# The sixth unit of odd heads: seeded by ScalarE in place of TensorE transposes and a VectorE addition

### What does this kernel compute?

```python
# x: (2708, 128), adj: (2708, 2708), Wq, Wk, Wv: (1024, 128), Wo: (128, 1024); n, d = x.shape; h = 8
q = (x @ Wq.T).reshape(d, n, h)
k = (x @ Wk.T).reshape(d, n, h)
v = (x @ Wv.T).reshape(d, n, h)
a = jnp.einsum('dnh,dmh->dnm', q, k) * d ** (-0.5)
a = a + adj + adj
a = jax.nn.softmax(a, axis=2)
out = jnp.einsum('dnm,dmh->dnh', a, v).reshape(n, h * d)
x = _layernorm(x + out @ Wo.T)
```

### What does the change do?

In odd heads the unit u = 5 is handled like the units with even u: ScalarE seeds it right after the exponential of unit 3, and TensorE adds two logit matmuls; the bare logits, the transposes (four in MAIN, three in REST) and VectorE's addition of that unit are left out there. Even heads keep them. The turned adjacency gets an eighteenth tile in SBUF, for which one of two buffers of GpSimd's sums is given up, and the tables of a block are loaded by as many transfers as before, one of them with two tiles in place of one.

```diff
@@
+        EITHER = 5
@@
-        def is_seeded(u):
-
-            return u % 2 == 0
+        def is_seeded(j, u):
+
+            return u % 2 == 0 or (j == 1 and u == EITHER)
+
+        def seeds_until(j, u):
+
+            return 6 * j + sum(is_seeded(j, x) for x in range(u + 1))
+
+        def plains_until(j, u):
+
+            return 5 * j + sum(not is_seeded(j, x) for x in range(u + 1))
@@ load_tables (SP)
+                    elif u % 2 == 0 or u == EITHER:
+                        sp.dma_start(adj_turned[:, seed_at(u):seed_at(u) + 2, 0:kind.w],
+                                     adj_t[c * P:(c + 2) * P, bass.ds(first.n0, kind.w)]
@@ unit (PE)
-                if is_seeded(u):
-                    pe.wait_ge(seeded, 6 * turn + u // 2 + 1)
+                if is_seeded(s.j, u):
+                    pe.wait_ge(seeded, seeds_until(turn, u))
+                    if u == EITHER:
+                        pe.sem_inc(exp_done[1 - s.j], -UNITS)
@@ two_heads (ACT)
-                        if not is_seeded(u):
-                            act.wait_ge(added, 5 * turn + u // 2 + 1)
+                        if not is_seeded(s.j, u):
+                            act.wait_ge(added, plains_until(turn, u))
                         act.activation(probs[:, u, :, 0:w], psS[:, slot:slot + 2, 0:w], ACT.Exp, scale=2.0)\
                             .then_inc(exp_done[s.j], 1)
-                        if u in (0, 2, 4, 6, 8):
+                        if u + 2 < UNITS and is_seeded(s.j, u + 2):
                             act.wait_ge(exp_done[s.j], u + 1)
                             seed(s, u + 2)
@@ fold_sums (POOL)
-                    moved_sums = moved[0:HD + 1, g % 2, 0:w]
+                    moved_sums = moved[0:HD + 1, 0:w]
@@ two_heads (DVE)
-                    adds = {u: max(0, spread(len(jobs), u) - 1) for u in range(1, UNITS, 2)}
+                    adds = {u: max(0, spread(len(jobs), u) - 1) for u in range(UNITS) if not is_seeded(s.j, u)}
```

More of the change, by code:

```diff
@@ L136, in program @@
         hn = work[:, 2 * NPAD:3 * NPAD].rearrange("p (t f) -> p t f", f=P)
-        SIZES = [("rows", BT * N), ("turned", 17 * BW), ("natural", BT * 5 * P), ("probs", UNITS * 1024),
+        SIZES = [("rows", BT * N), ("turned", 18 * BW), ("natural", BT * 5 * P), ("probs", UNITS * 1024),
                  ("junk", 4 * CW), ("k_max", N), ("k_exp", NPAD), ("q_max", BW), ("q_exp", BW),
-                 ("v_raw", 2 * T * HD), ("v_pad", 2 * T * 32), ("sums", 2 * BW), ("moved", 2 * BW)]
+                 ("v_raw", 2 * T * HD), ("v_pad", 2 * T * 32), ("sums", 2 * BW), ("moved", BW)]
         at, spot = 0, {}
@@ L146, in program @@
         adj_rows = spot["rows"].rearrange("p (t n) -> p t n", t=BT)
-        adj_turned = spot["turned"].rearrange("p (c n) -> p c n", c=17)
+        adj_turned = spot["turned"].rearrange("p (c n) -> p c n", c=18)
         adj_natural = spot["natural"].rearrange("p (t e m) -> p t e m", t=BT, e=5)
@@ L157, in program @@
         obuf = [spot["sums"][:, j * BW:(j + 1) * BW] for j in range(2)]
-        moved = spot["moved"].rearrange("p (i n) -> p i n", i=2)
+        moved = spot["moved"]
         KQ = 9 * HD
@@ L323, in pair @@
             return 2 * ((u + j) % 2)
-        def is_seeded(u):
-            return u % 2 == 0
+        def is_seeded(j, u):
[4 more added lines that the diff above has]
+            return 5 * j + sum(not is_seeded(j, x) for x in range(u + 1))
         def seed_at(u):
-            return 3 * (u // 2)
+            return 3 * (u // 2) + (2 if u == EITHER else 1 if u > EITHER else 0)
         def add_at(u):
-            return 3 * (u // 2) + 2
+            return 3 * (u // 2) + 2 + (1 if u >= EITHER else 0)
         def chunks_of(s):
@@ L497, in load_tables @@
                 kind = first.kind
[L498 to L501, removed]
-                                     .rearrange("(c p) n -> p c n", p=P)).then_inc(tables_in, 16)
[L503 to L507, removed]
-                                     .rearrange("(t p) m -> p t m", p=kind.rt)).then_inc(tables_in, 16)
[L509 to L513, removed]
@@ new lines, in load_tables @@
+                for u in range(UNITS):
+                    c = 2 * u
+                    if u == UNITS - 1:
+                        sp.dma_start(adj_turned[:, seed_at(u), 0:kind.w], adj_t[c * P:(c + 1) * P, bass.ds(first.n0, kind.w)])\
+                            .then_inc(tables_in, 16)
+                        sp.dma_start(adj_turned[0:TAIL, seed_at(u) + 1, 0:kind.w],
+                                     adj_t[(c + 1) * P:N, bass.ds(first.n0, kind.w)]).then_inc(tables_in, 16)
+                    elif u % 2 == 0 or u == EITHER:
+                        sp.dma_start(adj_turned[:, seed_at(u):seed_at(u) + 2, 0:kind.w],
+                                     adj_t[c * P:(c + 2) * P, bass.ds(first.n0, kind.w)]
+                                     .rearrange("(c p) n -> p c n", p=P)).then_inc(tables_in, 16)
+                    else:
+                        sp.dma_start(adj_turned[:, add_at(u), 0:kind.w],
+                                     adj_t[(c + 1) * P:(c + 2) * P, bass.ds(first.n0, kind.w)]).then_inc(tables_in, 16)
+                    if u % 2:
+                        sp.dma_start(adj_natural[0:kind.rt, 0:kind.nt, u // 2, :],
+                                     adj[bass.ds(first.n0, kind.w), c * P:(c + 1) * P]
+                                     .rearrange("(t p) m -> p t m", p=kind.rt)).then_inc(tables_in, 16)
@@ L881, in two_heads @@
                     pe.sem_inc(taken, -freed[0])
-                pe.sem_inc(seeded, -12)
+                pe.sem_inc(seeded, -seeds_until(1, UNITS - 1))
                 pe.sem_inc(v_padded, -2)
@@ L1094, in two_heads @@
                 act.sem_inc(logits, -2 * UNITS)
-                act.sem_inc(added, -10)
+                act.sem_inc(added, -plains_until(1, UNITS - 1))
                 act.sem_inc(pv_rounds, -2 * ROUNDS)
@@ L1170, in _ @@
             cleared_parts = clear(spot["v_pad"], 0.0)
-            cleared_parts = clear(adj_turned[:, 16, :], 0.0)
+            cleared_parts = clear(adj_turned[:, 17, :], 0.0)
             cleared_parts = clear(part_max[:, :, :, :], 0.0)
@@ L1402, in add @@
                 bank, w = pair(s.j, u) + 1, s.kind.w
-                dve.wait_ge(plain, 5 * turn + u // 2 + 1)
+                dve.wait_ge(plain, plains_until(turn, u))
                 dve.tensor_tensor(psS[:, bank, 0:w], psS[:, bank, 0:w], adj_turned[:, add_at(u), 0:w], ALU.add)\
@@ L1444, in two_heads @@
                     dve.sem_inc(parted, -made)
-                dve.sem_inc(plain, -10)
+                dve.sem_inc(plain, -plains_until(1, UNITS - 1))
                 if after:
```

### What does the profiler show before the change?

One profiled execution on the slowest core, in us unless ns is written; L12 is line 12 of the kernel. 1 busy time (PEld: TensorE's weight loads), 2 busy tenths in 40 slices (PEclk: granted clock), 3 DMA queues, 4 the chain that ended last, 5 costly groups with the idle time before them and its releaser, 6 DMA issues. The chain is left out here.

```text
span 14415.0 us, 290060 instructions
## 1 busy us (share of the span) xinstructions
PE 13611.5 (94%) x87478; PEld 5757.4 (40%) x87478; DVE 12612.7 (87%) x39755; ACT 12348.9 (86%) x14253; POOL 4823.7 (33%) x9237
## 2 busy tenths in 40 slices
PE   5779999999999999999999899999999999999998
PEld 3323333333333333333333333333334444444445
DVE  3779999998999998899999899999979999699995
ACT  1469999998999998899999899999979999699994
POOL 0013333333333333333333333333333333233331
PEclk8889999999999999999999999999989999799999
DMA  7263233333222222222222222222223333233334
GB/s 271 88 163 61 60 60 62 60 60 82 58 55 55 57 56 68 68 57 56 55 56 58 80 55 58 55 55 58 55 71 74 76 75 74 73 75 75 74 74 143
DMA packets 1250310, 1069.79 MB, mean 74 GB/s; under 512 B 854241, under 2 KB 1082609, under 8 KB 1242086
## 3 DMA queue, kind: packets, MB, share of 16 engines
q1 hardware_dynamic: 1250210, 1068.58, 29.0%
HBM read 974.25 MB, written 105.40 MB: 75 GB/s over the span
## 5 line engine op out<-in xcount | busy, mean ns | idle before, releaser
L1387 DVE CUSTOM_DVE_ANT_0 arena<-psP,arena 128x452 f32<-128x452 f32 (+3 forms) x16896 | 9967.5, 621 | 1201.2 <-PE psP L796 1048.8
L1082 ACT ACTIVATE arena<-psS 128x1024 f32<-128x1024 f32 (+1 forms) x8448 | 7649.8, 915 | 1013.0 <-PE psS L801 770.7
L796 PE MATMUL psP<-arena 72*128 72x452 bf16 (+1 forms) x16893 | 5560.1, 364 | 297.9 <-DVE part_max L1387 284.0
L801 PE MATMUL psS<-arena 75*128 75x512 bf16 (+1 forms) x16896 | 5310.6, 359 | 150.9 <-ACT psS L1060 91.4
L1060 ACT ACTIVATE psS<-arena 128x1024 f32<-128x1024 f32 (+1 forms) x4608 | 4272.2, 927 | 295.3 <-DMA arena<-adj_t 149.2
L833 PE MATMUL psO<-arena 128*32 128x512 f32 (+4 forms) x36864 | 4201.8, 528 | 0.4 <-ACT arena L1082 0.4
L796 PEld LDWEIGHTS psP<-arena 72*128 72x128 bf16 (+1 forms) x16893 | 1754.1, 106 | 4535.9 <-DVE part_max L1387 3400.8
L1207 POOL TENSOR_TENSOR arena<-arena 9x512 f32<-9x512 f32 (+1 forms) x2304 | 2621.9, 1138 | 184.7
L1404 DVE TENSOR_TENSOR psS<-psS,arena 128x512 f32<-128x512 f32 (+1 forms) x3840 | 2425.4, 632 | 97.4 <-PE psS L801 97.0
L801 PEld LDWEIGHTS psS<-arena 75*128 75x128 bf16 x16896 | 1649.6, 100 | 1240.5 <-ACT psS L1060 487.7
L823 PE MATMUL psS<-ident,arena 128*128 128x128 f32 (+1 forms) x14080 | 2135.1, 270 | 0.0
(11 more groups left out here) (130 smaller groups left out, 3005.6 us busy)
## 6 DMA issues: line engine op xcount, KB each, us to landing
arena<-k_parts SPq DMA_DIRECT2D x1536, 380.8 KB
arena<-q_parts SPq DMA_DIRECT2D x3072, 24.0 KB
arena<-v_tiles SPq DMA_DIRECT2D x768, 88.0 KB, 3.0
arena<-in_adj SPq DMA_DIRECT2D x20, 2708.0 KB, 12.4
arena<-in_adj SPq DMA_DIRECT2D x38, 1354.0 KB, 8.7
adj_t<-arena SPq DMA_DIRECT2D x105, 256.0 KB, 2.0
arena<-q_parts SPq DMA_DIRECT2D x1536, 15.5 KB
arena<-adj_t SPq DMA_DIRECT2D x15, 1536.0 KB
```

The lines of the kernel that those rows point to most:

```text
L796: pe.matmul(psP[0:r, c % 3, 0:w], q_max[s.j][0:KQ, t * P:t * P + r], k_max[s.j][0:KQ, cc * CW:cc * CW + w], start=True, stop=True).then_in ...
L801: return pe.matmul(psS[:, pair(s.j, u) + x, 0:kind.w].rearrange("p (t n) -> p t n", t=kind.nt), k_exp[s.j][0:KQ + 3, c * P:(c + 1) * P], q ...
L1082: act.activation(probs[:, u, :, 0:w], psS[:, slot:slot + 2, 0:w], ACT.Exp, scale=2.0)\
L1387: dve.tensor_tensor_reduce(junk[0:r, c % 3, 0:w], psP[0:r, c % 3, 0:w], adj_rows[0:r, t, cc * CW:cc * CW + w], 1.0, LOWEST, ALU.add, ALU.m ...
```

### What were the times without the change?

| what | before |
|---|---|
| time, median of 3 runs | 14429.65 us (14407.41 to 14430.19) |
| profiled execution, its own time | 14416.82 us |
| span of the profile | 14415.0 us |
| TensorE (PE) busy, from 1900 to 10700 us, in MAIN | 8480.97 of 8800 us |
| ScalarE (ACT) busy there | 8029.28 us |
| VectorE (DVE) busy there | 7924.45 us |
| PE busy, from 10700 to 14140 us, in REST | 3358.84 of 3440 us |
| ACT busy there | 3039.72 us |
| DVE busy there | 3130.83 us |
| from one odd head's copy of its sums (L1070) to the next odd head's, in MAIN | 5000.34 to 5037.68 us |

### What happened to the run time?

Run time went up by 1.2%.

The changed kernel took 14562.75 us (median of 4 runs, 14541.39 to 14665.95) against 14418.53 us before (median of 4 runs, 14388.63 to 14430.19): the ratio is 1.0115, with a 95% interval of 1.0078 to 1.0152. The change made the kernel slower by about 1%. The profiled execution took 14561.96 us with a span of 14560.2 us, 145 us more than the span before.

What follows compares the result with a forecast made beforehand. The prediction took TensorE to bound the attention. Losses of 77 us in MAIN and 0 to 10 us in REST stood behind a forecast of 14500 us, slower by 0.5%, with a range of 14370 to 14565 us.

Steps and rivals of the forecast that it cites:

- TensorE sets the pace: Attention: TensorE was said to bound it, busy 96% of MAIN and 98% of REST, against ScalarE's 91% and 88%.
- the seed comes too late: Sixth unit, odd MAIN heads: seed forecast to run 4.80 to 5.83, TensorE there at 5.07, waiting about 0.8 us to save 0.44.
- the delay is not taken back: Odd MAIN heads behind the sixth unit: TensorE was said to have no spare time to recover its 0.3 to 0.37 us.
- 256 pairs times 0.3 us are 77 us: MAIN: forecast total loss, with TensorE 0.3 us late in each of 256 head pairs.
- 0.3 to 0.37 us: Odd MAIN heads: how late TensorE was forecast to go on after the sixth unit's wait, less the 0.44 us saved.
- The REST term: REST, sixth unit: wait 0.2 us, save about 0.28, lose as little again at unit 6; nothing to 10 us in 128 pairs.

### Why the prediction had the right cause and half the size

The main cause of the measured outcome: in odd heads of MAIN TensorE now stands 0.88 us at the sixth unit (u = 5), because ScalarE cannot have the new seed, its copy of the adjacency into PSUM, ready any sooner, and the seed saves TensorE only 0.45 us of work there. An odd MAIN head became 0.43 us longer (18.36 to 18.79 us), which in 256 heads is 110 us; an odd REST head became 0.12 us longer, 15 us in 128 heads. Together they are 125 of the 145 us between the two profiled spans; the medians of the runs differ by 144 us.

- That TensorE sets the pace was right. With the seed left out, and with it the adjacency of that unit, everything else as in the change, a pair of MAIN heads took 36.93 us in place of 37.36 before, and the kernel 14305.15 us, a ratio of 0.9914 to the time before (0.9885 to 0.9943). So in MAIN all that the change takes from TensorE comes back as time when it need not wait.
- That the seed comes too late was right, and it is the place that costs, not the amount of ScalarE's work. The same change in even heads, where ScalarE had 0.39 us of idle time ahead of the next exponential in the trace before, lost about half as much: ratio 1.0047 (1.0029 to 1.0064), 37.57 us a pair against 37.80 with the change in odd heads. Half the seed, which shortens the wait to 0.46 us, gave the time of before: 1.0006 (0.9986 to 1.0027).
- That the delay is not taken back was right too. From the sixth unit on, TensorE stayed 0.43 us late to the end of the odd head. The tempting answer, that only the standing still at this unit costs, does not hold: when TensorE did 1.0 us of other work in this place, it waited at the seventh unit in its turn, and a pair still took 37.65 us. ScalarE runs without a gap from the exponential of the second unit to that of the sixth.
- The step that failed is the size of a term of the sum, the loss of a MAIN pair: "256 pairs times 0.3 us are 77 us". It was 0.43 us in an odd head, and 110 us. The prediction put the wait at about 0.8 us, ended it with the seed's own end, and then entered the lower end of its 0.3 to 0.37 us. In the trace the wait was 0.88 us, as TensorE began 0.14 us after the seed's end. Of this, 0.05 us is the step from one engine to the other, and the rest a semaphore decrement that the changed code puts between the wait and the logits; with the decrement moved ahead of the wait, a pair took 37.73 us.
- The REST term was small and low as well: 0 to 10 us were forecast, and 15 were lost. By the starts in the trace TensorE stood about 0.34 us at the sixth unit and not 0.2, for 0.29 us saved, and about 0.05 us more at the seventh.
- The prediction had no term for the even heads. Those of the fourth MAIN block became 0.20 us longer (18.88 to 19.08 us), 13 us in 64 heads. They did so without the seed too; the cause stays open.
- The forecast of 14500 us lay 70 us above the time before, a little less than its own terms (77 and 0 to 10 us), and 144 us were measured. The direction and the mechanism were right; that 14562.75 us lies inside the range of 14370 to 14565 us, 2 us from its end, is owed to the width of the range and not to the sum. The last 7 us of the spans were not traced to a cause.

The Trainium skill (Perfetto Trace Analysis, section Identifying the Most-Contended Engine) advises to optimize the engine with the highest occupancy first, with TensorE's headroom judged by other measures than the busy share of its matmuls. Here the trace agrees that the engine with the longest busy time sets the pace, since taking 0.44 us from TensorE without a new wait gave 0.9914; but handing that work to an engine that is 91% busy gave 1.0115. The same page (section Optimizing Scalar/DVE Operations) says that where ScalarE is not saturated but causes bubbles on other engines, breaking up instructions may let work finish sooner. No run here shows that: half the seed brought the wait from 0.88 to 0.46 us, but left out a tile's adjacency, and a seed cut in two, with both halves copied, was not tried.

### What carries over to other kernels?

When work moves from the engine that sets the pace to one that is 91% busy, the shares of busy time do not decide. Take from the timeline when the second engine can have the new piece ready and when the first one comes for it: the price is that difference less what is saved, and filling the wait only moves it if the second engine has no gap up to the next meeting point. Add the time from the producer's end to the consumer's start, and leave no other instruction behind the wait.

### What did the runs show of the hardware?

- TensorE's logits began 0.05 us after the end of ScalarE's seed when the wait stood right ahead of them, and 0.14 us after it with one semaphore decrement in between; the weights came 0.11 us after it in that case. Where nothing is waited for, such an instruction was not seen to cost time: with the same decrement in the sixth unit of the kernel before, the logits begin 0.38 us after the two scores ahead of them, and 0.39 us after such a pair in a unit that has none.
- ScalarE's copy of 128 x 512 numbers into PSUM held it 0.54 us from start to start, that of 128 x 1024 numbers 0.96 us. Half the size was 56% of the time, so that cutting a late seed in two would cost ScalarE about 0.12 us, an estimate from these two rows.
